# Row maxima of attention scores taken four heads at a time, and the last queries computed in the banks of the values

## The edit

The first pass of a step for batches 1 to 3 issues its four heads together, into banks 0 and 1, and VectorE takes their maxima in one reduction over 128x1024 in place of two over 128x512. Each step's scores now wait for the maxima of the step before. Bank 1 is no longer free for the queries of batches 2 and 3, so these go through banks 6 and 7, in which values and output projection also live, with waits for each to leave. In the steps of batches 0 and 1 the query work moves: both expert sums and the norm statistics to step 0, the int8 rounding to step 1, the transpose to step 2, the projection and its scaling to step 3; the second turn of the queries moves behind the last values of the batch. In batch 1 the output projection of batch 0 moves one step later, to steps 4 and 5. GpSimd issues the gathers of chunks 4 and 5 ahead of the first queries' work.

```diff
@@ -394,3 +394,3 @@
-            return 6 + c % 2 if c < HC else 1
+            return 6 + c % 2 if c < HC else 6
@@ -423,6 +423,5 @@
-        def scored(b, r, j):
+        def query_bank(p):
-            half = CB * NH // 4
-            return r + 1 if b == 0 else half + ((b - 1) * half + r) * 2 + j + 1
+            return 6 if p < 2 else 7
@@ -678,3 +677,3 @@
-            for c in range(HC):
+            for c in range(6):
                 gathers(c)
@@ -682,4 +681,2 @@
             query_parts(0)
-            gathers(4)
-            gathers(5)
             query_parts(1)
@@ -886,3 +883,3 @@
                 act.wait_ge(s_x3t, p + 1)
-                bank = 6 if p < 2 else 1
+                bank = query_bank(p)
                 nc.scalar.copy(QXT[:, :, p * S:(p + 1) * S], kc_view(S)(ps[:, bank, :].bitcast(BF16))).then_inc(s_x3c, 1)
@@ -948,7 +945,7 @@
                         p = b + 2
-                        if r == 3:
+                        if r == 1:
                             norm_half(4 + p, range(p * CB, (p + 1) * CB))
-                        if r == 4:
+                        if r == 2:
                             queries_in(p)
-                        if r == 6:
+                        if r == 5:
                             queries_high(p * CB)
@@ -959,3 +956,3 @@
                         tail(b - 2, 2)
-                    if b and r == 3:
+                    if b and r == (4 if b + 2 < B else 3):
                         tail(b - 1, 0)
@@ -1376,6 +1373,5 @@
                 dve.wait_ge(s_qmm, p + 1)
-                bank = 7 if p < 2 else 1
                 for i in range(CB):
                     c = p * CB + i
-                    nc.vector.scalar_tensor_tensor(W3[:, c, :], ps[:, bank, i * D:(i + 1) * D], sx[:, c:c + 1], swq_b[:],
+                    nc.vector.scalar_tensor_tensor(W3[:, c, :], ps[:, 7, i * D:(i + 1) * D], sx[:, c:c + 1], swq_b[:],
                                                    ALU.mult, ALU.mult).then_inc(s_qscale, 1)
@@ -1403,12 +1399,10 @@
-            def score_max(b, r, j=None):
-
+            def score_max(b, r):
+                n = b * SR + r
                 c2, q = r // (NH // 4), r % (NH // 4)
-                dve.wait_ge(s_smm, scored(b, r, j))
-                m = mx[:, c2, 4 * q:4 * q + 4].rearrange("p (i two) -> p two i", two=2)
-                if j is None:
-                    o = ps[:, 2 * (r % 2):2 * (r % 2) + 2, :].rearrange("p a (i m) -> p a i m", i=2)
-                else:
-                    m, o = m[:, j, :], ps[:, 0, :].rearrange("p (i m) -> p i m", i=2)
-                nc.vector.tensor_reduce(m, o, AX.X, ALU.max).then_inc(s_smax, 1)
+                bank = 2 * (r % 2) if b == 0 else 0
+                dve.wait_ge(s_smm, n + 1)
+                nc.vector.tensor_reduce(mx[:, c2, 4 * q:4 * q + 4].rearrange("p (i two) -> p two i", two=2),
+                                        ps[:, bank:bank + 2, :].rearrange("p a (i m) -> p a i m", i=2),
+                                        AX.X, ALU.max).then_inc(s_smax, 1)
@@ -1416,3 +1410,3 @@
-                dve.wait_ge(s_smax, scored(b, SR - 1, 1 if b else None))
+                dve.wait_ge(s_smax, (b + 1) * SR)
                 for c2 in range(CB):
@@ -1483,13 +1477,12 @@
                     if b + 1 < B:
-                        score_max(b + 1, r, 0)
-                        score_max(b + 1, r, 1)
+                        score_max(b + 1, r)
                     if b + 2 < B:
                         p = b + 2
-                        if r < 2:
-                            experts_out(p * CB + r)
-                        if r == 2:
+                        if r == 0:
+                            experts_out(p * CB)
+                            experts_out(p * CB + 1)
                             pair_stats(p)
-                        if r == 3:
+                        if r == 1:
                             quant_pair(p)
-                        if r == 5:
+                        if r == 3:
                             query_scale(p)
@@ -1504,5 +1497,5 @@
                         tail(b - 1, 1)
-                    if b and r == 4:
+                    if b and r == (5 if b + 2 < B else 4):
                         tail(b - 1, 2)
-                    if b and r == 5:
+                    if b and r == (6 if b + 2 < B else 5):
                         tail(b - 1, 3)
@@ -1908,5 +1901,5 @@
                 elif p == 2:
-                    pe.wait_ge(s_ms, 1)
+                    pe.wait_ge(s_qtc, HC)
                 else:
-                    pe.wait_ge(s_qtc, p * CB)
+                    pe.wait_ge(s_oev, 2)
                 transposes(ps[:, bank, :], chunk_pieces(QC, p, CB), ident_b, BF16).then_inc(s_x3t, 1)
@@ -1922,3 +1914,3 @@
                     for k in range(KC):
-                        ins = nc.tensor.matmul(ps[:, bank, i * D:(i + 1) * D], QXT[:, k, c * P:(c + 1) * P], WQT[:, k, :],
+                        ins = nc.tensor.matmul(ps[:, 7, i * D:(i + 1) * D], QXT[:, k, c * P:(c + 1) * P], WQT[:, k, :],
                                                start=(k == 0), stop=(k == KC - 1))
@@ -1932,3 +1924,5 @@
                     pe.wait_ge(s_qtc, c)
-                elif c >= HC or c % CB:
+                elif c >= HC:
+                    pe.wait_ge(s_oev, 2 * (p - CB) + 1)
+                elif c % CB:
                     pe.wait_ge(s_qscale, (p + 1) * CB)
@@ -1938,18 +1932,19 @@
-            def scores(b, r, j=None):
+            def scores(b, r):
                 c2, q = r // (NH // 4), r % (NH // 4)
+                n = b * SR + r
                 bank = 0
-                if j is None:
+                if b == 0:
                     bank = 2 * (r % 2)
                     if r >= 2:
-                        pe.wait_ge(s_smax, scored(b, r, j) - 2)
+                        pe.wait_ge(s_smax, n - 1)
                 else:
-                    pe.wait_ge(s_smax, scored(b, r, j) - 1)
-                    if r == 0 and j == 0:
-                        pe.wait_ge(s_mt, b)
+                    pe.wait_ge(s_smax, n)
+                if b and r == 0:
+                    pe.wait_ge(s_mt, b)
                 if q == 0:
                     pe.wait_ge(s_qtc, b * CB + c2 + 1)
-                for h in (range(4 * q, 4 * q + 4) if j is None else (4 * q + j, 4 * q + j + 2)):
-                    ins = nc.tensor.matmul(ps[:, bank + (h % 2 if j is None else 0), (h % 4 // 2) * S:(h % 4 // 2 + 1) * S],
+                for h in range(4 * q, 4 * q + 4):
+                    ins = nc.tensor.matmul(ps[:, bank + h % 2, (h % 4 // 2) * S:(h % 4 // 2 + 1) * S],
                                            QT[rows(h), h // 2, (b * CB + c2) * P:(b * CB + c2 + 1) * P],
@@ -1987,6 +1982,11 @@
                         pe.wait_ge(s_qtc, HC)
+                    if b in (1, 2):
+                        pe.wait_ge(s_qtc, (b + 2) * CB)
                     if b >= 2:
                         pe.wait_ge(s_x4l, b - 1)
-                if r == HP // 2 and b:
-                    pe.wait_ge(s_oout, b)
+                if r == HP // 2:
+                    if b:
+                        pe.wait_ge(s_oout, b)
+                    else:
+                        pe.wait_ge(s_qscale, 3 * CB)
                 for h in (2 * r, 2 * r + 1):
@@ -2011,2 +2011,4 @@
                         pe.wait_ge(s_lg1, b)
+                    if b == 0:
+                        pe.wait_ge(s_qscale, C)
                     transposes(ps[:, 7, :], chunk_pieces(QC, b, CB), ident_b, BF16).then_inc(s_otr, 1)
@@ -2023,2 +2025,4 @@
                     pe.wait_ge(s_oev, 2 * min(b + 1, B - 1) + 1)
+                    if b == 0:
+                        pe.wait_ge(s_qtc, C)
                     if b == B - 1:
@@ -2051,3 +2055,3 @@
                     if b + 1 < B:
-                        scores(b + 1, r, 0)
+                        scores(b + 1, r)
                     if b and r == 1:
@@ -2056,8 +2060,6 @@
                         turn_out(b, 0)
-                    if b and b + 1 < B and r == 0:
-                        queries_turn((b + 1) * CB + 1)
                     if b + 2 < B:
-                        if r == 4:
+                        if r == 2:
                             queries_in(b + 2)
-                        if r == 5:
+                        if r == 3:
                             queries(b + 2)
@@ -2069,8 +2071,7 @@
                         tail(b - 2, 3)
-                    if b and r in (3, 4):
-                        tail(b - 1, r - 3)
+                    at = 4 if b + 2 < B else 3
+                    if b and r in (at, at + 1):
+                        tail(b - 1, r - at)
                     if r:
                         values(b, r - 1)
-                    if b + 1 < B:
-                        scores(b + 1, r, 1)
                 if b + 1 < B:
@@ -2078,2 +2079,4 @@
                 values(b, HP - 1)
+                if b + 2 < B:
+                    queries_turn((b + 2) * CB + 1)
```

(13 more changed lines are left out.)

## What the kernel has to compute

```python
q = _qdq(x) @ _qdq(wq).T + bq
kv = cond @ wkv.T + bkv
k, v = jnp.split(kv, 2, axis=-1)
...
attn = jax.nn.softmax(jnp.einsum('bnhd,bmhd->bhnm', q, k) * scale, axis=-1)
o = jnp.einsum('bhnm,bmhd->bnhd', attn, v).reshape(B, N, C)
out = _qdq(o) @ _qdq(wp).T + bp
```

## Where the time went without the edit

| what | value |
|---|---|
| median of 3 runs | 545.49 us |
| profiled execution, its own time | 546.84 us |
| its span | 545.1 us |
| TensorE busy | 419.2 us (77%) |
| VectorE busy | 307.1 us (56%) |
| ScalarE busy | 189.1 us (35%) |
| row maxima, L1413, 56 reductions | 42.4 us busy, 764 ns each |
| first pass of scores, L1954, 128 matmuls | 28.0 us busy, 348 ns each |

### Its profile

The page is one execution under the profiler, slowest core; times in us unless marked ns, Lnnn a source line. Parts: engine busy times, 40 slices in busy tenths (PEclk is TensorE's granted clock), DMA queues, the critical chain, the costliest instruction groups (busy, mean ns, idle before and its releaser), DMA issues.

```text
span 545.1 us, 7373 instructions
## 1 busy us (share of the span) xinstructions
PE 419.2 (77%) x2252; PEld 275.9 (51%) x2252; DVE 307.1 (56%) x870; ACT 189.1 (35%) x378; POOL 172.5 (32%) x249
## 2 busy tenths in 40 slices
PE   2342799399998999638576578869788899999990
PEld 1221566288777878413233234425566555655570
DVE  4999269445655436997756673565578422222233
ACT  2662656334333412325243344335531111221110
POOL 9422633665545055558130041020204000000023
PEclk9999999799999999765688686788979999999996
DMA  7908800145546533022001924010541111111014
GB/s 234 321 8 244 248 2 0 46 144 160 157 132 132 111 97 88 10 68 79 0 1 43 411 67 155 27 32 2 179 130 58 49 30 49 38 40 58 30 39 135
DMA packets 46758, 52.54 MB, mean 96 GB/s; under 512 B 5017, under 2 KB 41633, under 8 KB 46722
## 3 DMA queue, kind: packets, MB, share of 16 engines
q1 hardware_dynamic: 42162, 39.62, 22.4%
q0 software_dynamic: 4560, 12.46, 9.2%
HBM read 38.83 MB, written 13.24 MB: 96 GB/s over the span
## 4 chain that ended last, share of the span: by engine, by line
PE 56%; DVE 25%; issue 6%; POOL 6%; DMA 3%; ACT 3%; POOLq 0%; DVEq 0%; ACTq 0%
PE ps L2117 9%; PE ps L1625 9%; PE ps L1831 7%; PE ps L2136 4%; PE ps L1996 4%; DVE mx L1413 4%; PE ps L1847 4%; PE ps L1640 3%; PE ps L1641 3%; PE ps L1642 3%; DVE X L1266 3%; PE ps L1954 2%; PE ps L1740 2%; PE ps L1756 1%; DVE X L1287 1%
## 5 line engine op out<-in xcount | busy, mean ns | idle before, releaser
L1413 DVE TENSOR_REDUCE mx<-ps 128x2 f32<-128x512 f32 (+1 forms) x56 | 42.4, 764 | 40.9 <-PE ps L1954 40.7
L2117 PE MATMUL ps<-WG,xtT 128*128 x120 | 56.4, 593 | 0.5 <-ACT xtT L988 0.5
L645 POOL DMA_INDIRECT x<-tokens,src_i x47 | 45.1, 960 | 34.3 <-PE ps L1625 29.1
L1831 PE MATMUL ps<-W,x0T 128*128 x188 | 50.2, 391 | 1.7 <-issue 1.7
L943 ACT ACTIVATE PT<-ps 128x1024 f32<-128x1024 f32 x32 | 32.7, 1023 | 50.3 <-PE ps L1976 50.3
L1954 PE MATMUL ps<-KT,QT 64*128 64x256 f16 x128 | 28.0, 348 | 22.5 <-DVE mx L1413 21.7
L1996 PE MATMUL ps<-PT,V 128*32 128x256 f32 x256 | 42.2, 458 | 0.9 <-DVE X L1454 0.7
L709 POOL DMA_INDIRECT XN<-expert_out,slot_i x8 | 7.7, 958 | 105.5 <-DMA expert_out<-yt 103.3
L1592 DVE TENSOR_TENSOR ht<-QC,ps 128x512 f32<-128x512 f32 x15 | 10.3, 686 | 54.1 <-ACT QC L997 54.1
L1831 PEld LDWEIGHTS ps<-W,x0T 128*128 128x128 f32 x188 | 36.5, 196 | 7.0 <-issue 2.1
L655 POOL DMA_INDIRECT y<-expert_out,slot_i x32 | 30.6, 956 | 25.9 <-DMA expert_out<-y 16.7
(11 more groups left out here) (313 smaller groups left out, 917.9 us busy)
## 6 DMA issues: line engine op xcount, KB each, us to landing
WG<-in_L_ffn_gate_up_proj SPq DMA_DIRECT2D x8, 1024.0 KB, 8.5
W<-in_L_ffn_we SPq DMA_DIRECT2D x48, 128.0 KB, 3.0
expert_out<-y SPq DMA_DIRECT2D x47, 128.0 KB, 1.9
WD<-in_L_ffn_down_proj SPq DMA_DIRECT2D x8, 512.0 KB, 8.3
dispatched<-QXT SPq DMA_DIRECT2D x1, 1920.0 KB, 7.7
xt<-dispatched SPq DMA_DIRECT2D x15, 128.0 KB, 2.2
expert_out<-yt SPq DMA_DIRECT2D x15, 128.0 KB, 1.7
CX<-in_ctx SPq DMA_DIRECT2D x1, 1024.0 KB, 5.6
```

Source lines behind the costliest of these rows:

```text
L645: nc.gpsimd.indirect_dma_start(out=x0[i % XBUF][:], out_offset=None, in_=xn_d.ap(), in_offset=bass.IndirectOffsetOnAxis(ap=src0_i[:, i:i + ...
L1413: nc.vector.tensor_reduce(m, o, AX.X, ALU.max).then_inc(s_smax, 1)
L1831: ins = nc.tensor.matmul(ps[:, i % 2, 0:2 * P], x0T[i % 2][:, k, :], W0[:, e, k, :], start=(k == 0), stop=(k == KC - 1))
L2117: ins = nc.tensor.matmul(ps[:, 2 * (i % 2) + half, :], xtT[i % 2][:, k, :], WG[:, e, k, half * I1:(half + 1) * I1], start=(k == 0), stop=( ...
```

## Expected

It took attention steps between 250 and 365 us to be bound by handoffs between the engines, by neither engine alone. Its terms, 8 + 1.5 + 3 - 4.5, made 8 us less: 537.5 us, range 531.5 to 543.5.

## Timing with the edit

New time over old: 0.9654, so faster.

The changed kernel takes 527.33 us, the median of 4 runs (526.27 to 527.98), against 545.97 us for the kernel before in the same session. The ratio is 0.9654, with a 95% interval from 0.9614 to 0.9693: 18.6 us less.

A forecast was written before the change was run, and what follows sets the result against it.

The forecast's parts named there:

- The direction: Whole kernel: predicted faster with chance 0.83, the same with 0.10, slower with 0.07.
- the mechanism: Attention steps: one round trip per step instead of two, its maximum hidden behind values and next second pass in quiet steps.
- The step that failed: First-pass scores in the attention: about 8 us of TensorE's 14.1 us of waits for row maxima were to go.
- the sum: Whole kernel: 8 + 1.5 + 3 - 4.5 = 8 us less.
- The reason given for the waits: Attention steps with one bank: VectorE's work between the two halves holds TensorE; one second half's scores came 3.11 us late.
- The shorter reduction: VectorE's maxima: one reduction over 128x1024 replaces two halves, 4.8 us less work, perhaps 1.5 us of it on the path.
- The waits for the turned maxima: End of a batch: last maxima come ahead of the last but one values, about 1 us off each of three waits.
- the values were to wait about 2.5 us for the output projection: Batch 1: the second four value steps wait in the same step for the projection's result, a cost of about 2.5 us.
- the shared banks and the late turn of the queries: Shared banks and queries turned after the last values: some 2 us more.
- The road to a slower kernel: Steps 0 and 1: packed VectorE work and bank 6 and 7 waits lengthen rounding waits, about 549 us; slower, chance 0.07.

## Looking back

### Why the prediction was wrong in size, and where it was right

**The direction was right, the size and the way of the gain were not.** 537.5 us was forecast, with 531.5 to 543.5 as the range; 527.3 us was measured. The gain was 18.6 us and not 8. One part of the mechanism held: in a bare step the maximum is hidden behind the values, and the wait of 0.35 us that such a step had is gone.

**The main cause is the order on TensorE: with a second bank, all four heads' scores of a step stand ahead of the values, so VectorE gets its next maximum, and all its queue behind it, without waiting for the values.** With the scores moved behind the values and the joint maximum and both banks kept (only batch 1's output projection is added one maximum earlier, as the new order needs), the kernel took 551.3 us instead of 527.3, so that place is worth 24 us. In the profiles of these two kernels batches 0 to 2 of the attention, the three that the change acts on, took 120.1 and 96.4 us, of which TensorE was idle for 47.1 and 32.1 us (before: 115.7 and 32.9 us). The bank alone, with the scores in halves and the second still behind the values, took 544.3 us against 556.4 with one bank, which is 0.9963 of the kernel before with an interval that reaches 1.0. The Trainium skill's page "TensorE: Matmul & The Clock Gate", section "Architectural detail: the array is 16× 32×32, not 1× 128×128", says that VectorE's queue is strictly first in, first out; the trace agrees: in the changed kernel the attention output starts at 279.87 us, behind the maximum written ahead of it, which started at 278.73 us.

**The step that failed: the gain was taken from TensorE's waits for the maxima, of which 8 of 14.1 us were to go.** They didn't: they were 15.8 us after. The 18 waits, of 3.1 us at most, went, and two waits of 7.89 and 6.17 us came, where VectorE did two expert sums (4.00 us) and the norm statistics (5.5 and 3.5 us with the small instructions behind them) in the first step of batches 0 and 1. Idle time of TensorE in these three batches stayed at 32.9 and 32.1 us; what shrank was its busy time, from 82.9 to 64.3 us, and no term of the sum stood for that. The reason given for the waits was also read a little off: it had VectorE's other work between the two halves of a step, but VectorE took the two maxima of a step with nothing between them, and TensorE's second half waited behind VectorE's work of the step before.

**Where the busy time went: a shorter step, which the slower kernels with the second bank have too, and the clock.** A bare step at full clock, one with no query or output work in it, took 2.55 us before and 1.76 us after; only 0.35 us of the difference was a wait. With the scores behind the values it took 1.75 us, and with the halves in two banks 1.76 us, and these kernels took 551.3 and 544.3 us. So the short step is not what separates the fast kernel from the slow ones. That 0.8 us times 24 steps is 19 us, and the three batches became 19.3 us shorter, is a coincidence: in those slower kernels the short step was given back in idle time, 47.1 and 40.5 us where the kernel before had 32.9. The change did both. The denser steps took about 10 us of the 18.6 us of busy time, read from the kernel with the scores behind the values, which was busy for 73.0 us at a mean clock of 0.74, where the kernel before was busy for 82.9 us at 0.75; the other 8.7 us stand in batch 2, at the higher clock. And the place of the scores keeps the idle time from growing. Two halves in two banks, both ahead of the values, were not run, so of the 17 us between 544.3 and 527.3 us the share of issuing the four together is not known.

**The clock was left out of the sum.** Batch 2 went from 35.11 us at a granted clock of 0.74 to 24.66 us at 1.00. The same instructions of batch 2 as in the kernel before took 30.33 us when a run had them at 0.98, so about 4.8 us of those 10.4 us are the clock and 5.7 us the denser and reordered work; this is an estimate from three traces and not shown by a run that changes the clock alone. It holds for the profiled executions: over a whole run the mean clock was 0.88 to 0.92 of full in the changed kernel and 0.86 to 0.91 in the kernel before. In the kernel before, batch 2 began at a granted clock of 0.50, half clock or 1.2 GHz, after TensorE had idled 1.72 and 1.40 us around the last values; in the changed kernel it had idled 0.48, 0.58 and 1.90 us around the same place and the clock stayed at the upper level, 2.4 GHz. What tipped it is open. The Trainium skill's page "TensorE: Matmul & The Clock Gate", section "What's actually happening", says that a gate passes only part of the array's clock pulses depending on how busy the engine has lately been; the two traces agree, as the clock was at half behind 1.72 and 1.40 us of idle time and at full behind 0.48 and 0.58 us, though the 1.90 us did not bring it down. With 48 small matmuls put into idle time of the kernel before, one profile had 0.95 in batch 2 and 0.70 in batch 1 (0.74 and 0.81 without them), and the kernel took 546.0 us, no gain.

**The shorter reduction may have been undersized.** It was taken as 4.8 us less work with 1.5 us on the path. One reduction over 128x1024 took 1.22 us against 2 x 0.69 us. With the reduction cut in two again the kernel took 530.8 us, 3.4 us more than 527.3, but in the profiles only 0.8 us of this stands in the three batches in which the reductions run. Which of the two is its price is open.

**Three small terms held.** The waits for the turned maxima were to fall from 5.7 us by 3 and fell to 2.4 us. In batch 1 the values were to wait about 2.5 us for the output projection, and waited 3.03 us. For the shared banks and the late turn of the queries 2 us were set, and a transpose waited 1.9 us for the copy of the queries. That last agreement is luck as much as sizing: on the same layout with the scores in halves, the kernel took 556.4 us, 11 us more than before, though moving the query work alone cost nothing (545.6 us). What of the 11 us is the banks and what the order wasn't taken apart.

**The road to a slower kernel did not come.** It needed the waits for rounding to grow from 9.7 us; they fell to 2.7 us, with 3.9 us more at transposes put down to the attention output.

### What to carry to other kernels

When two engines run in lockstep on in-order queues, read the busy and the idle time of each stage apart, and price a change in both: denser issue and a higher clock stand in no wait, and a bare step that became shorter can be given back in idle time elsewhere, as it was here in two kernels. Put the instruction that feeds the other engine ahead of the long work it does not depend on, and spend a bank on that; here the bank with the scores still in halves was worth 12 us, and issuing them together and ahead of the values 17 us more. Packing the other engine's side work into the first steps can cost long stalls and still pay, if it frees the bank.

### What the runs showed of the hardware that had not been expected

- Four score matmuls took the time of two. A half held heads of one parity, so both its matmuls read the same 64 partitions: two took 0.39 us from first start to last end. Four heads of both parities took 0.39 us as well (0.60 and 0.61 us at half clock). The second pass gained too: the matmuls that follow the halves had been out of step by one, so that each ran beside one of another kind. The 128 matmuls that subtract the turned maxima were busy 28.0 us before and 17.9 us after, but this is not 10 us of time: two of them that run beside each other count once, and a part is the clock (343 and 296 ns each). The Trainium skill's page "TensorEngine Tiling (Array Packing)", section "Key Properties", says that tiles of the array run independently and in parallel; the two traces agree. It was not enough by itself: with these pairs kept and the scores behind the values the kernel took 551.3 us.
- The same instructions took from 540.32 us, at a mean granted clock of 0.914, to 548.37 us, at 0.859, in nine runs of the kernel with the query work moved; the changed kernel's four runs lay within 1.7 us. One profile of such a kernel is one draw of the clock.
